# Constant rows written in another phase, a weight matrix composed transposed, and more places for relative rows, in a two-layer transformer kernel

### What is the reference?

```python
# second layer, attention (hd = 8, r = 4, MAX_POS = 128)
pos = jnp.arange(T)
dist = jnp.clip(pos[None, :] - pos[:, None], -MAX_POS + 1, MAX_POS - 1) + MAX_POS - 1
R = E[dist]
bias = jnp.einsum('bhqd,kqd->bhqk', q, R)
scores = scores + bias
attn = jax.nn.softmax(scores, axis=-1)
...
# second layer, feed-forward (D = 128, F = 512, 32 primitives of rank 64)
def _compose_weight(logits, A, B):
    vals, idx = jax.lax.top_k(logits, TOP_K)
    w = jax.nn.softmax(vals / TEMPERATURE)
    A_sel = A[idx]
    B_sel = B[idx]
    return jnp.einsum('k,kir,kro->io', w, A_sel, B_sel)
W1 = _compose_weight(fc1_logits, fc1_A, fc1_B)
W2 = _compose_weight(fc2_logits, fc2_A, fc2_B)
h = jax.nn.gelu(jnp.einsum('bsd,df->bsf', x, W1))
return jnp.einsum('bsf,fd->bsd', h, W2)
```

### What does the change do?

The writes of the constant rows (zeros for the queries, ones for the keys) move from the block that loads the first weights into the first attention of batch 0. The second matrix is composed as its transpose, in one product of 512 columns for each of 16 steps, copied to SBUF, turned by four transposes and copied again. Relative rows get RW = 4 + 2048 // 384 = 9 places instead of 4; the five new ones lie in `hT`, a tile that is idle in the second attention. A tile's bias is fetched after the store of two tiles later, where it was the store of one tile later.

```diff
-def attend_quads(nc, tag, b, QT, KT, V, L, attn, con, s_near, s_rest):
+def attend_quads(nc, tag, b, QT, KT, V, L, attn, con, s_near, s_rest, fill=None):
...
+            @block.sync
+            def _(sp):
+                if fill is not None:
+                    zp, zero_rows, one_rows, s_fill = fill
+                    sp.dma_start(zero_rows.rearrange("r (a c) -> r a c", c=C), spread(zp[0:MR - KR, 0:1, 0:C], [MR - KR, H * N // 2 // C, C])).then_inc(s_fill, 16)
+                    sp.dma_start(one_rows.rearrange("r (a c) -> r a c", c=P), spread(con["ones"][0:KM - KR, :].unsqueeze(1), [KM - KR, 2 * GKV * N // P, P])).then_inc(s_fill, 16)
...
# attend_direct
+    RW = 4 + TOK // REL
...
-        rows = ph.sb("rows", [P, 4, REL])
+        near = ph.sb("rows", [P, 4, REL])
+        rows = [near[:, i, :] for i in range(4)] + [spare[:, i * REL:(i + 1) * REL] for i in range(RW - 4)]
...
-        s_wr = [ph.sem(f"wr{i}") for i in range(4)]
+        s_wr = [ph.sem(f"wr{i}") for i in range(RW)]
...
                     act.wait_ge(s_rel, u + 1)
-                    if u >= 4:
-                        act.wait_ge(s_wr[u % 4], 16 * (u // 4))
-                    nc.scalar.activation(rows[:, u % 4, :], psT[:, rel_at(u) % RR, 0:REL], ACT.Copy).then_inc(s_rows, 1)
+                    if u >= RW:
+                        act.wait_ge(s_wr[u % RW], 16 * (u // RW))
+                    nc.scalar.activation(rows[u % RW], psT[:, rel_at(u) % RR, 0:REL], ACT.Copy).then_inc(s_rows, 1)
...
-                    sp.dma_start(scratch[u % QT_N][:, 0:REL], rows[:, u % 4, :]).then_inc(s_wr[u % 4], 16)
+                    sp.dma_start(scratch[u % QT_N][:, 0:REL], rows[u % RW]).then_inc(s_wr[u % RW], 16)
...
-                    sp.wait_ge(s_wr[u % 4], 16 * (u // 4 + 1))
+                    sp.wait_ge(s_wr[u % RW], 16 * (u // RW + 1))
...
                             store(u)
-                        if 0 <= u - 1 < TILES:
-                            fetch(u - 1)
+                        if 0 <= u - 2 < TILES:
+                            fetch(u - 2)
...
# sparse_experts
-        ps1, ps2 = psO[:, 0:512], psO[:, 512:1024].rearrange("p (f c) -> p f c", c=C)
+        ps1, ps2 = psO[:, 0:512], psO[:, 512:1024]
...
                 dve.wait_ge(s_mm, 2)
-                v.tensor_copy(W2[:], ps2).then_inc(s_w12, 1)
+                v.tensor_copy(junk[:, 0:DFF], ps2).then_inc(s_w12, 1)
+                dve.wait_ge(s_mm, 3)
+                v.tensor_copy(W2[:], ps1.rearrange("p (f c) -> p f c", c=C)).then_inc(s_w12, 1)
...
+                for k in range(KT_C):
+                    last = nc.tensor.matmul(ps2, B2[:, k, :], A2[:, k, :], start=k == 0, stop=k == KT_C - 1)
+                last.then_inc(s_mm, 1)
+                pe.wait_ge(s_w12, 2)
                 for f in range(FT):
-                    for k in range(KT_C):
-                        last = nc.tensor.matmul(ps2[:, f, :], A2[:, k, f * P:(f + 1) * P], B2[:, k, :], start=k == 0, stop=k == KT_C - 1)
+                    last = nc.tensor.transpose(ps1[:, f * C:(f + 1) * C], junk[:, f * P:(f + 1) * P], idf[:])
                 last.then_inc(s_mm, 1)
...
                     else:
-                        pe.wait_ge(s_w12, 2)
+                        pe.wait_ge(s_w12, 3)
...
# the block that loads the first weights
-                sp.dma_start(fill_q.rearrange("r (a c) -> r a c", c=C), spread(zp[0:MR - KR, 0:1, 0:C], [MR - KR, H * N // 2 // C, C])).then_inc(s_fill, 16)
-                sp.dma_start(fill_k.rearrange("r (a c) -> r a c", c=P), spread(ones[0:KM - KR, :].unsqueeze(1), [KM - KR, 2 * GKV * N // P, P])).then_inc(s_fill, 16)
                 sp.wait_ge(s_in, 96)
```

More of the change, by code:

```diff
@@ L564, in _, with attend_direct @@
                         key_rows(sp, KT[:, 0], kd[0], j, i, slice(0, nv // GKV), nv).then_inc(s_near, 16)
-def attend_direct(nc, tag, QT, KT, V, attn, con, EBT, scratch, qd, kd, parts, s_one, s_near, s_rest, s_last, s_parts):
+def attend_direct(nc, tag, QT, KT, V, attn, con, spare, EBT, scratch, qd, kd, parts, s_one, s_near, s_rest, s_last, s_parts):
     PB, J, GRP = (H // 4) * QT_N, 4, 4
@@ L1947, in sandwich @@
                 project(nc, f"p0{b}", b, xn, w[:, 0:C], w[:, C:2 * C], w[:, 2 * C:3 * C], QT, KT, V, idf, qd[b], kd[b], s_near, s_rest, -SCORE_SCALE, pre=(wp, bp, preT), logits=(npi, L))
-                attend_quads(nc, f"t0{b}", b, QT, KT, V, L, y, con, s_near, s_rest)
+                attend_quads(nc, f"t0{b}", b, QT, KT, V, L, y, con, s_near, s_rest, (zp, fill_q, fill_k, s_fill) if b == 0 else None)
         middle(nc, "o0", y, wo, bo, xn, X, xr, hT, rt, logits, idf)
@@ L1968, in sandwich @@
             project_pair(nc, "p1", xn, w[:, 0:C], wk2[:], wv, QT, KT, V, idf, qd, kd, (qp, kp), s_near, SCORE_SCALE, kb)
-            attend_direct(nc, "t1", QT, KT, V, y, con, EBT, scratch, qd, kd, (qp, kp), s_one, s_near, s_rest, s_last, s_parts)
+            attend_direct(nc, "t1", QT, KT, V, y, con, hT, EBT, scratch, qd, kd, (qp, kp), s_one, s_near, s_rest, s_last, s_parts)
         finish(nc, "f", y, wo, X, hT, W1, W2, out_rows, idf)
```

### What did one profiled run look like?

The page is one execution under the profiler, slowest core; times in us unless marked ns, Lnnn a source line. Parts: engine busy times, 40 slices in busy tenths (PEclk is TensorE's granted clock), DMA queues, the critical chain, the costliest instruction groups (busy, mean ns, idle before and its releaser), DMA issues. The chain is left out here.

```text
span 1598.5 us, 37820 instructions
## 1 busy us (share of the span) xinstructions
PE 1346.5 (84%) x14415; PEld 898.5 (56%) x14415; DVE 898.6 (56%) x2426; ACT 808.8 (51%) x1571; POOL 729.4 (46%) x1348
## 2 busy tenths in 40 slices
PE   0899999989999998417699446999999999999957
PEld 0477777746777777315476312555555565555535
DVE  2456666636666664672223164666665767777652
ACT  0455555545555554200222063666765777777653
POOL 1166666615666664006155413545454555555500
PEclk9999999999999999558899765999998999999988
DMA  6520000035000000351145356777777676677500
GB/s 176 111 49 2 2 2 2 2 73 86 2 2 2 2 2 2 108 195 45 59 82 108 46 120 194 212 193 197 200 181 182 182 199 188 184 195 190 149 1 27
DMA packets 114925, 158.04 MB, mean 99 GB/s; under 512 B 15464, under 2 KB 100328, under 8 KB 113328
## 3 DMA queue, kind: packets, MB, share of 16 engines
q1 hardware_dynamic: 107960, 150.74, 35.8%
q0 software_dynamic: 6784, 4.87, 2.3%
HBM read 87.73 MB, written 67.83 MB: 97 GB/s over the span
## 5 line engine op out<-in xcount | busy, mean ns | idle before, releaser
L437 ACT ACTIVATE t_Pt<-t_psT 128x512 f32<-128x512 f32 x512 | 278.8, 595 | 231.1 <-PE t_psT L331 231.1
L379 DVE CUSTOM_DVE_ANT_0 t_Z<-t_psS,a0b_L 128x1024 f32<-128x1024 f32 x256 | 310.1, 1220 | 147.2 <-issue 144.0
L870 ACT ACTIVATE t_Pt<-t_psT 128x512 f32<-128x512 f32 x512 | 286.3, 596 | 127.2 <-PE t_psT L677 68.1
L331 PE MATMUL t_psT<-idf,t_Z 128*128 128x128 f32 x2048 | 278.1, 279 | 11.1 <-POOL t_Z L402 8.1
L402 POOL TENSOR_SCALAR t_Z<-t_Z,t_m 128x1024 f32<-128x1024 f32 x256 | 287.2, 1122 | 0.0
L331 PEld LDWEIGHTS t_psT<-idf,t_Z 128*128 128x128 f32 x2048 | 222.4, 143 | 100.4 <-issue 54.3
L764 DVE TENSOR_REDUCE t_mm<-t_psS 128x1 f32<-128x640 f32 (+1 forms) x256 | 219.3, 857 | 87.3 <-PE t_psS L663 54.0
L663 PE MATMUL t_psS<-a1b_KT,a1b_QT 72*128 72x512 bf16 (+3 forms) x672 | 210.8, 343 | 0.8 <-DVE t_mm L765 0.8
L706 PE MATMUL t_psO<-t_Pt,t_Vh 128*32 128x128 f32 x4096 | 168.4, 283 | 0.5 <-ACT t_Pt L870 0.5
L290 PE MATMUL t_psS<-a0b_KT,a0b_QT 72*128 72x512 bf16 x512 | 153.9, 382 | 5.1 <-PEq L78 3.3
L860 ACT ACTIVATE t_rows<-t_psT 128x384 f32<-128x384 f32 x256 | 125.8, 492 | 52.5 <-DMA relative_rows<-t_rows 42.6
(11 more groups left out here) (333 smaller groups left out, 1533.1 us busy)
## 6 DMA issues: line engine op xcount, KB each, us to landing
relative_rows<-t_rows SPq DMA_DIRECT2D x256, 192.0 KB, 3.6
t_A<-relative_rows SPq DMA_DIRECT2D x192, 192.0 KB, 3.6
t_A<-relative_rows SPq DMA_DIRECT2D x64, 128.0 KB, 2.9
a1b_QT<-query_parts SPq DMA_DIRECT2D x24, 192.0 KB
x_B<-in_b SPq DMA_DIRECT2D x1, 4096.0 KB
x_A<-in_a SPq DMA_DIRECT2D x1, 4096.0 KB
a0b_QT<-query_parts SPq DMA_DIRECT2D x6, 576.0 KB
a0b_KT<-key_parts SPq DMA_DIRECT2D x18, 192.0 KB
```

Source lines behind the costliest of these rows:

```text
L331: last = nc.tensor.transpose(psT[:, half, k * P:(k + 1) * P], Z[:, j, kt * P:(kt + 1) * P], idf[:])
L379: nc.vector.tensor_tensor_reduce(out=Z[:, j, :], in0=psS[:, j % 2, :], in1=L[:, qt, :], scale=1.0, scalar=3e38, op0=ALU.add, op1=ALU.min, ...
L437: nc.scalar.activation(Pt[:, qt % 2, j, half * (N // 2):(half + 1) * (N // 2)], psT[:, half, :], ACT.Exp).then_inc(s_exp, 1)
L870: nc.scalar.activation(Pt[:, q % PR, :], psT[:, unit_item(G, i) % RR, :], ACT.Exp).then_inc(s_exp, 1)
```

### What were the times without the change?

| what | value |
|---|---|
| time, median of 3 runs | 1597.62 us (1597.53 to 1607.02) |
| profiled execution, its own time | 1600.26 us |
| its span | 1598.5 us |
| TensorE busy (share of the span) | 1346.5 us (84%) |
| VectorE busy | 898.6 us (56%) |
| ScalarE busy | 808.8 us (51%) |
| GpSimd busy | 729.4 us (46%) |
| mean granted TensorE clock | 0.92 |

### Did it help?

The changed kernel took 1557.88 us (median of 4 runs, 1555.13 to 1559.42), the kernel before 1598.39 us (median of 4, 1597.53 to 1607.02). The profiled execution has a span of 1553.4 us, 45.1 us less than before. The two profiled executions took 1600.26 and 1555.13 us; the second is the fastest of its four, so they lie 4.6 us further apart than the medians.

What follows compares the result with a forecast made beforehand. The prediction took SyncE's issuing to bound the start and a nearly always busy TensorE the second attention. Its sum was 1597.6 - 13.5 - 11 + 1, about 1574 us, range 1561 to 1587.

Steps and rivals of the forecast that it cites:

- The start: Ahead of the first layer norm: moving the two constant-row transfers out of SyncE's issuing pulls the rest forward about 13.5 us.
- The composed matrix: Second composition: new form some 3 us longer, mostly hidden by TensorE's 16.7 us idle for expert rows; 1 us added.
- the second attention: Relative product: nine places remove nearly all waits for row copies, some returning as bias waits; 11 of 17.6 us gained.
- way to slower: Second attention: later fetch delays bias, 2 us on a tenth of 256 tiles; start gains nothing; about 1615 us; slower 0.04.

### Why was the prediction wrong?

The prediction was 1574 us, faster by 24 us; the kernel became faster by 40.5 us, to 1557.88 us. The direction was right and the size was not: one term of the sum was too small, and it stood on the wrong mechanism.

The start was right. The claim was that two transfers of constant rows hold SyncE for 10.24 and 3.88 us ahead of a barrier, that everything else is a chain behind it, and that about 13.5 us would go. The first score product came 14.8 us earlier. With this move alone the kernel took 1588.75 us beside 1601.98 us, a ratio of 0.9932 (0.9896 to 0.9968). The claim that the transfers cost nothing in their new place held in three of the five traces that have the move; in the other two, the changed kernel's among them, the first attention took 2.4 and 3.7 us longer than before, and why is open.

The composed matrix was right in that it doesn't matter: 1 us was added to the sum, and the trace shows none. The claim that the new form takes some 3 us longer was too high. I took its 32 passes of 512 columns from the first matrix, at 16.4 us, but those begin at a granted clock of 0.50; the transposed passes, at 1.00, took 13.9 us, and with the turn (0.7 us) and the wait ahead of it (0.8 us) the new form is 0.9 us longer than the old form's 14.5 us. TensorE waits for the expert rows either way, 15.5 us after and 16.7 us before.

The step that failed is the second attention: "Nine places should remove nearly all of these waits; some of it will come back as score tiles that wait for a bias fetched later. I count 11 of the 17.6 us." The 11 us had no working behind them. The gain there was 30.4 us in the two traces, and its cause, the later fetch, is the part that I had booked as a price. The main cause of the measured outcome is the later fetch. With the nine places taken back to four and only the later fetch kept, the kernel took 1557.69 us, the same as with both; with nine places and the fetch put back where it was, 1587.22 us; with both put back, 1590.1 us. The later fetch is worth 27 to 32 us; the five added places moved the median by 2.9 us with the early fetch and by nothing with the later one, which is not told from zero.

The reason is the order in SyncE's queue. Ahead of a fetch SyncE waits until that tile's store has landed. In the kernel before the fetch comes behind the next tile's store, so the store it waits for was issued just before the last one, and a further store takes its turn only when the store two before it has landed. In the loaded stretch of the kernel before, 960 to 1250 us, SyncE stood 132.0 of 290 us at that wait; with the fetch another store later, 6.8 of 270 us in the changed kernel. The Trainium skill (DMA: Bandwidth & Descriptors, Anatomy of one DMA — SWDGE (gpsimd) path) states that any wait on a semaphore takes place on the issuing sequencer, ahead of the dispatch; the 132.0 us on SyncE's own track agree with that. In the kernel before the standing cost time only while queries and keys were loaded through the same queue: in the 280 us behind that stretch SyncE stood at the wait for 137.8 us, and TensorE kept the pace of the changed kernel (2906 and 2899 instructions in 240 us). Why it cost nothing there is not shown.

I read the profile's releaser, the store of the rows, as a lack of places. It was the symptom: the places were full since the stores behind a standing fetch weren't issued. The queue's own waits name the fetch. It fits that a fetch that is later by one tile made the bias come earlier: VectorE's waits for it fell from 26.7 to 10.8 us in the kernel after, and to 2.8 us with four places and the later fetch, but rose to 62.6 us with nine places and the earlier fetch.

The size was missed for a second reason. I priced the waits by the idle time of one group of products, 22.0 us. The trace shows the lost progress of the stage at 30.6 us, by instructions of TensorE in equal stretches. 22.1 us of it lie in the 240 us that follow the stage's first 40 us. There the kernels with the later fetch ran 2899 and 2905 instructions, with nine places and with four, and the four kernels with the early fetch 2574 to 2632. The other 8.5 us lie in the first 40 us, in which the clock stood at its lower level (1.2 GHz, granted 0.50) throughout before and rose to 2.4 GHz within them after. These go with the places more than with the fetch (242 and 216 instructions with nine places, 138 to 175 with four), but in one profile each, and the medians don't show them.

The lower clock is part of the loss in the kernel before, but not needed for it. At 1203 us its clock fell, after a wait of TensorE of 1.67 us for a row copy, and in 1207 to 1219 us, at a granted clock of 0.50 to 0.55, TensorE ran 96 instructions in 12 us, 8.0 per us, where it otherwise ran 12.1. In the 40 us around this it ran 406; two other kernels with the early fetch ran 401 and 402 in that stretch at a granted clock of 1.00, with 6.4 us of idle time. No run separates the clock's share from the waits' own.

The prediction's way to slower does not follow from its own numbers: 2 us more on a tenth of the 256 tiles are 51 us, which with a start that gains nothing and the other terms kept gives about 1639 us and not 1615.

### What carries over to other kernels?

Where one queue both stores and fetches back, look at what the queue itself waits for before adding buffers: a wait for a landing stands in the way of all that is issued behind it. Put the fetch so far behind its store that the landing is past when the queue comes to it (here two tiles later, at 2.0 us per tile, against a median landing of 2.1 to 2.4 us, 2.7 us at most while queries and keys are loaded). More buffers did not cure it here: with the early fetch they moved the wait from ScalarE to VectorE. When short waits end on the engine that bounds a stage, count its progress in equal stretches rather than the idle time of one group: here 30.6 us of progress stood behind 22.0 us of idle time.

### What did the runs show of the hardware that was not expected?

The same stores of 192 KB landed sooner in the kernels with the later fetch: the medians are 2.1 to 2.4 us there and 3.3 to 3.6 us in the four kernels with the early one. In the late stretch in which both kernels move data at the same rate (190 and 185 GB/s), the DMA engines' busy share was 0.71 before and 0.62 after. Why the packets take less time was not tried.

The issue time of a transfer is not its own. The zeros took 10.24 us to issue behind 4 MB of other transfers and 0.92 us in the first attention; the ones took 3.88 us in the first place and 36 to 39 us in the second, behind the zeros. SyncE had nothing else to issue there, and in three of five traces the first attention took no longer for it. That the queue's backlog sets it is a guess from these numbers.
